# Routing of the first 32 tiles moved to earlier heads of the last two attention turns

### What does this kernel compute?

```python
att = jnp.einsum('bthd,bshd->bhts', q, k) / math.sqrt(hs)
att_prob = jax.nn.softmax(att, axis=-1)
att_v = jnp.einsum('bhts,bshd->bthd', att_prob, v)
x = _layernorm(x + att_v.reshape(B, T, C) @ W_out.T + b_out)
...
scores = jax.nn.sigmoid((xf @ gate_w.T).astype(jnp.float32))
_, sel = jax.lax.top_k(scores + expert_bias[None, :], TOP_K)     # TOP_K = 2 of 8
top_scores = jnp.take_along_axis(scores, sel, axis=1) * ROUTE_SCALE
...
for e in range(NUM_EXPERTS):
    h = jax.nn.silu(routed @ w1[e].T) * (routed @ w3[e].T)
    out_r = out_r + jnp.where(m, h @ w2[e].T, 0)
shared = jax.nn.silu(xf @ sw1.T) * (xf @ sw3.T) @ sw2.T
```

### What was edited?

The five places at which VectorE does its share of the routing, and the round of TensorE's transposes, get other numbers. Nothing else differs, and no operation is added or taken out.

```diff
-        DVE_SCORES, DVE_FIRST, DVE_SECOND, DVE_WEIGHTS, DVE_ROUTED = (-2, 10), (-2, 11), (-1, 5), (-1, 10), (-1, 14)
-        ACT_LOAD, ACT_ROUTE, ACT_SPLIT, PE_ROUTED = 4, 4, 15, 7
+        DVE_SCORES, DVE_FIRST, DVE_SECOND, DVE_WEIGHTS, DVE_ROUTED = (-2, 8), (-2, 10), (-2, 11), (-1, 2), (-1, 8)
+        ACT_LOAD, ACT_ROUTE, ACT_SPLIT, PE_ROUTED = 4, 4, 15, 4
```

### What does the profiler show before the change?

The page is one execution under the profiler, slowest core; times in us unless marked ns, Lnnn a source line. Parts: engine busy times, 40 slices in busy tenths (PEclk is TensorE's granted clock), DMA queues, the critical chain, the costliest instruction groups (busy, mean ns, idle before and its releaser), DMA issues.

```text
span 764.2 us, 20493 instructions
## 1 busy us (share of the span) xinstructions
PE 739.3 (97%) x7004; PEld 530.9 (69%) x7004; DVE 631.3 (83%) x1353; ACT 521.8 (68%) x1069; POOL 501.4 (66%) x714
## 2 busy tenths in 40 slices
PE   4899999999999999999999899999999999999996
PEld 2456566556656656665544788888888888888886
DVE  6899999999999999999997557988666766666676
ACT  3298999998888889888888546454455544555442
POOL 7357788878778787777634655566665655655564
PEclk8599999999999999999999999999999999999999
DMA  6767666665665656656511744454565555555540
GB/s 169 180 171 192 175 174 188 171 193 159 165 170 150 181 150 179 164 159 170 141 31 38 205 116 114 117 132 118 151 127 125 130 127 127 130 127 119 128 107 29
DMA packets 202368, 108.93 MB, mean 143 GB/s; under 512 B 10536, under 2 KB 202280, under 8 KB 202280
## 3 DMA queue, kind: packets, MB, share of 16 engines
q1 hardware_dynamic: 198560, 105.22, 53.5%
q10 hardware_dynamic: 3720, 2.57, 1.3%
HBM read 73.41 MB, written 33.82 MB: 140 GB/s over the span
## 4 chain that ended last, share of the span: by engine, by line
PE 93%; DVE 2%; DMA 1%; issue 1%; ACT 1%; POOL 1%; ACTq 0%; POOLq 0%; SPq 0%; DVEq 0%
PE bank L1037 17%; PE bank L841 16%; PE bank L810 11%; PE bank L848 9%; PE bank L849 9%; PE bank L850 9%; PE bank L826 7%; PE bank L934 3%; PE bank L904 2%; PE bank L958 2%; PE bank L965 1%; PE bank L990 1%; DVE negmax L1188 1%; PE bank L869 1%; PE bank L974 1%
## 5 line engine op out<-in xcount | busy, mean ns | idle before, releaser
L1188 DVE TENSOR_REDUCE negmax<-bank 128x2 f32<-128x512 f32 x512 | 323.1, 679 | 15.1 <-PE bank L826 12.6
L666 ACT ACTIVATE probs<-bank 128x512 f32<-128x512 f32 x512 | 294.1, 613 | 46.6 <-PE bank L810 42.7
L784 ACT ACTIVATE q_stack<-k_stack 128x512 f32<-128x512 f32 x128 | 80.8, 631 | 152.1 <-DVE k_stack L1247 151.9
L826 PE MATMUL bank<-k_stack,q_stack 48*128 48x256 bf16 x1024 | 162.5, 280 | 8.7 <-DMA q_stack<-q_parts_dram 6.0
L810 PE MATMUL bank<-q_stack,k_stack 50*128 50x256 bf16 x1024 | 157.0, 273 | 1.1 <-ACT probs L666 0.9
L1247 DVE TENSOR_TENSOR k_stack<-bank,probs 128x512 f32<-128x512 f32 x128 | 88.3, 690 | 72.9 <-PE bank L850 67.0
L841 PE MATMUL bank<-probs,v_aug 128*32 128x256 f32 x2048 | 137.1, 385 | 0.2 <-ACT attT L677 0.2
L848 PE MATMUL bank<-x_hi,hi_w 128*128 128x512 f32 x288 | 126.4, 439 | 1.3 <-DVE res L1200 0.5
L810 PEld LDWEIGHTS bank<-q_stack,k_stack 50*128 50x128 bf16 x1024 | 75.6, 95 | 72.8 <-issue 35.9
L849 PE MATMUL bank<-x_hi,lo_w 128*128 128x512 f32 x288 | 114.0, 396 | 0.0
L850 PE MATMUL bank<-x_lo,hi_w 128*128 128x512 f32 x288 | 113.6, 394 | 0.0
(11 more groups left out here) (132 smaller groups left out, 1199.3 us busy)
## 6 DMA issues: line engine op xcount, KB each, us to landing
probs<-route_dram SPq DMA_DIRECT2D x128, 256.0 KB, 4.9
k_stack<-k_parts_dram SPq DMA_DIRECT2D x64, 192.0 KB, 4.2
q_stack<-q_parts_dram SPq DMA_DIRECT2D x62, 192.0 KB, 3.3
q_parts_dram<-q_parts SPq DMA_DIRECT2D x32, 192.0 KB, 2.1
k_parts_dram<-k_parts SPq DMA_DIRECT2D x32, 192.0 KB, 2.2
k_parts_dram<-k_parts SPq DMA_DIRECT2D x32, 128.0 KB, 2.0
q_parts_dram<-q_parts SPq DMA_DIRECT2D x32, 128.0 KB, 2.1
x_sb<-x SPq DMA_DIRECT2D x32, 128.0 KB, 2.2
```

Source lines behind the costliest of these rows:

```text
L666: nc.scalar.activation(probs[h][:], score_ps[bank(b, h)][:].rearrange("p (j t) -> p j t", j=NT), ACT.Exp).then_inc(exp_done, 1)
L784: nc.scalar.activation(act[n % DEPTH], gated[n % DEPTH] if n else up1_ps[0][:], ACT.Silu).then_inc(act_set, 1)
L826: mm = pe.matmul(max_ps[bank(b, h)][:, i * T:(i + 1) * T], q_stack[b.ring][first:last, h // 2, i * P:(i + 1) * P], k_stack[b.ring][first:l ...
L1188: nc.vector.tensor_reduce(negmax[b.ring % 2][:, :, column], max_ps[bank(b, head)][:].rearrange("p (i s) -> p i s", i=NT), AX_X, ALU.max, n ...
```

### How fast was the old version?

| | before |
|---|---|
| time, median of 3 runs | 767.27 us (766.0 to 767.48) |
| profiled execution | 766.04 us, span 764.2 us |
| TensorE matmul busy | 739.3 us, 97% of the span |
| VectorE, ScalarE, GpSimd busy | 631.3, 521.8, 501.4 us |
| share of the chain that ended last | PE 93%, VectorE 2%, DMA 1%, ScalarE 1% |
| granted TensorE clock, mean | 0.983 |

### Faster or slower?

Run time stayed within half a per cent, down by 0.26%.

The changed kernel takes 765.16 us (median of 12 runs, 764.35 to 765.58) against 767.24 us (median of 12, 766.0 to 767.91). The ratio is 0.9974, with a 95% interval of 0.9966 to 0.9982: about 2.0 us, or 0.26%, faster. The profiled execution has a span of 763.1 us (764.2 before).

A forecast was written before the change was run, and what follows sets the result against it. The prediction took TensorE to bound the kernel at the seam between attention and mixture, though waiting there for others. 1.0 - 0.6 - 1.2 = -0.8 us, with perhaps 0.4 more gained, gave 766.1 us from 767.27, range 764.5 to 767.9.

The forecast's parts named there:

- Sigmoid and bias ahead of head 9: Second turn from last: they push head 9's work back by about 1.2 us, delaying `max_rows` and `att_tok`; loss 1.0 us.
- The transposes in round 4: Last turn: routing weights are ready in round 4 and TensorE has slack behind the exponentials there; gain 0.6 us.
- The late statistics: Last turn: the later residual statistics, behind four routing operations in head 2, stay ahead of round 6 and cost nothing.
- The early loads: Start of the mixture: loads start 2 to 3 us earlier, mostly ending VectorE's 4.44 us wait; gain 1.2 us.
- smaller backlogs: Group 0 of the mixture: smaller backlogs of VectorE and GpSimd may add a gain of 0.4 us.
- The mixture carries it unchanged to the end: Mixture behind the seam: it carries the gain unchanged to the end of the kernel.

### Why was the prediction right, and where its terms were off?

It forecast 766.1 us, in a range of 764.5 to 767.9; measured were 765.16 us, against 767.24 before. **The cause is that the eight loads of the experts' routing weights start earlier, because the routing weights that they read are stored earlier.** The store is issued 3.9 us earlier, the loads start 3.0 us earlier, and so two chained waits at the start of the mixture vanish: VectorE's 4.44 us for the first weight, and TensorE's 1.50 us for `att_tok`, which VectorE computes behind its use of that weight. With only the loads held back by 2.8 us and all else as changed, the waits return (4.23 and 1.29 us) and the kernel takes 767.02 us, ratio 0.9997 to the kernel before (0.9988 to 1.0006).

The prediction had this mechanism as its largest gain. Its range of 3.4 us held no change at all too, and it gave a time within 0.2% a chance of 0.52 and one faster by more only 0.37, so the range alone says little. Of its three sizes two were too large and one too small, and their errors partly cancelled.

Times below are net of the 0.83 us by which the profile after was late before the change acts.

- *Sigmoid and bias ahead of head 9 delay that head by 1.2 us and the whole by 1.0.* The first half is right (`att_tok` came 1.18 us late). The loss was 0.3 us. TensorE did not wait for `att_tok` in the kernel before: it was ready at 403.64 us, and TensorE, busy with values and scores, reached round 6 at 404.20 us. So round 6 slipped 0.67 us only. ScalarE, which sets the pace there, was itself busy with exponentials until about 405.3 us, while the transposed data was there at 404.85 us. The next turn's first scores, which wait for the transfer of `max_rows`, came 0.76 us late, but ScalarE had other work until about 407 us before, and its exponentials came 0.31 us late. A delay passed on from engine to engine lost at each one the slack that this engine had.
- *The transposes in round 4, where TensorE has slack, gain 0.6 us in the last turn.* This step failed in part: the wait of 0.56 us went, but round 4 had no slack. Its scores came 0.66 us late, where the products ahead of the transposes had been 0.30 us late, and ScalarE waited 0.47 us for them. TensorE reached its last scores 0.25 us ahead of before, after being 0.31 us behind, so it did gain 0.56 us. But ScalarE had been set back in round 4: the last exponential started at 418.61 us against 417.69, still 0.09 us late, and TensorE then waited 0.31 us for ScalarE's `x1T_new` ahead of the output product. At the first product of the mixture only 0.2 us of the 0.6 was left. With VectorE's operations moved but the transposes left in the last round, that product was at -0.03 us, so moving the transposes gained nothing up to there; its worth is the earlier store. Loss and gain together came to +0.11 us, where +0.4 had been forecast.
- *The late statistics cost nothing.* Right, but narrowly: `x_new` was ready 0.14 us ahead of round 6. With the transposes left in the last round, round 6 came sooner and did wait 0.39 us for it.
- *The early loads gain 1.2 us, and ScalarE keeps 0.3 us of TensorE's 1.50; smaller backlogs may add 0.4.* The mechanism was right and the term too small: from the first product of the mixture to the output product in group 0, +0.11 became -1.89 us, a gain of 2.0 us. The vanished wait of 1.50 us brought 1.65 us up to the transposes of `x_new`, and ScalarE kept nothing back but added 0.35 us. It had waited 2.06 us for the same load, and as it ran earlier, TensorE's wait for its `x1T_new` shrank from 0.45 to 0.15 us.
- *The mixture carries it unchanged to the end.* Right: -1.90 us at the first down product, -1.89 at the last.

The sum by the traces is 0.31 - 0.20 - 2.0 = -1.9 us; forecast were 1.0 - 0.6 - 1.2 - 0.4 = -1.2 us. The loss was taken 0.7 us too large and the gain in the last turn 0.4 us too large, and the gain behind it, with the 0.4, was taken 0.4 us too small.

### What carries over to other kernels?

When TensorE waits for another engine, ask what that engine waited for: here a short wait of the bottleneck (1.50 us) was the end of a longer wait (4.44 us), and that one began at a DMA store issued 7.2 us before it ended. Moving such a store up can pay even where it delays other work: here `att_tok` came 1.18 us later, and of that only 0.31 us reached the exponentials, as each engine on the way had slack.

And try the places of a chain one by one. With the sigmoid and the bias back behind head 9, which was expected to be 0 to 1.0 us faster than the changed kernel, the rest of the chain held up the residual sum by 2.0 us, TensorE stood still for 2.15 us, and the kernel took 768.38 us, ratio 1.0022 to the kernel before.

### What did the hardware show beyond that?

- In the profiled execution of the kernel with the sigmoid back behind head 9, TensorE was busy for 1.67 us of the stretch from 408 to 410 us and worked on until 410.9 us; then it stood still for 2.15 us, and in that stand its granted clock fell from 1.00 to 0.50. It stayed at 0.50 until about 423 us, while TensorE was busy in all of each stretch from 414 to 422 us. In the changed kernel, whose longest wait there was 0.60 us, it stayed at 1.00.
- Routing operations of the same shape took 0.43 us as a rule, but longer while GpSimd ran a subtraction of its own. In the changed kernel's timeline:

```profile
408.24 1.26 POOL L478 TENSOR_TENSOR x_lo<-x1T,x_hi 128x512 fp32r<-128x512 f32 x1
...
408.40 0.42 DVE L1108 TENSOR_REDUCE best<-q_stack 128x32 f32<-128x256 f32 x1
...
408.86 0.93 DVE L1109 TENSOR_TENSOR q_stack<-q_stack,best 128x256 f32<-128x256 f32 x1
409.82 0.43 DVE L1114 TENSOR_TENSOR q_stack<-q_stack,rank_sb 128x256 f32<-128x256 f32 x1
```

  VectorE's operation at 408.86 us, which reads two tiles (0.93 us), ends 0.29 us behind GpSimd's; the reduction, which reads one tile, at 408.40 us, lay within the same subtraction and took 0.42 us. Before, the multiplication by ranks fell into that subtraction (407.11 us, 1.26 us long) and took 1.38 us, ending 0.29 us behind it too. The page "SBUF — State Buffer" of the Trainium skill, "Who interferes with whom", says that a VectorE instruction with two SBUF inputs contends with a GpSimd instruction that reads SBUF; both traces agree. Elsewhere it was GpSimd's operation that took longer: in the kernel before, two such VectorE operations at 411.63 and 412.12 us, within GpSimd's `x_new` (from 411.37 us), took 0.46 and 0.43 us, and `x_new` took 1.84 us against 1.58 us in the changed kernel, where no such operation overlapped it.
